# A Mamba layer with B·delta·u scaled and transposed instead of multiplied by diagonals, and a deformable layer without pair sums

**Profiler page.** One profiled execution on the slowest core, in us unless ns is written; L12 is line 12 of the kernel. 1 busy time (PEld: TensorE's weight loads), 2 busy tenths in 40 slices (PEclk: granted clock), 3 DMA queues, 4 the chain that ended last, 5 costly groups with the idle time before them and its releaser, 6 DMA issues. The chain is left out here.

```text
span 3708.8 us, 39711 instructions; the slowest of 8 cores (3658.2 to 3708.8 us)
## 1 busy us (share of the span) xinstructions
PE 3176.7 (86%) x15333; PEld 2134.4 (58%) x15333; DVE 1938.6 (52%) x1804; ACT 1235.3 (33%) x2313; POOL 2150.2 (58%) x1173
## 2 busy tenths in 40 slices
PE   2799999999999999999999999999887777487746
PEld 1565656666565666565666655666565565366644
DVE  3455455555554555545555545555455455365546
ACT  1444444444344444444444434444210111011101
POOL 0455455555445555545555545555478788778886
PEclk9899999999999999999999999999876787688768
DMA  6867668777667777756877766877455555546553
GB/s 162 116 128 161 111 111 111 124 146 146 135 111 112 111 150 149 141 111 111 111 134 144 154 119 111 111 112 151 131 151 169 154 168 168 166 131 176 166 172 115
DMA packets 457090, 506.44 MB, mean 137 GB/s; under 512 B 284331, under 2 KB 369478, under 8 KB 427206
## 3 DMA queue, kind: packets, MB, share of 16 engines
q1 hardware_dynamic: 406740, 345.32, 51.5%
q0 software_dynamic: 47360, 157.32, 14.6%
q10 hardware_dynamic: 2802, 1.25, 0.2%
HBM read 444.55 MB, written 59.26 MB: 136 GB/s over the span
## 5 line engine op out<-in xcount | busy, mean ns | idle before, releaser
L636 POOL TENSOR_TENSOR states_C<-states,C_rows 128x1024 f32<-128x1024 f32 x512 | 1202.5, 2352 | 1083.2 <-PE y L748 991.9
L835 DVE TENSOR_TENSOR_SCAN states<-dA,states_kept,scan_ring 128x512 f32<-128x512 f32 x960 | 1173.0, 1266 | 930.1 <-PE scan_ring L732 732.3
L732 PEld LDWEIGHTS scan_ring<-B_diagonals,delta_u_turned 128*128 128x128 f32 x7680 | 927.3, 192 | 225.9 <-issue 218.3
L732 PE MATMUL scan_ring<-B_diagonals,delta_u_turned 128*128 128x128 f32 x7680 | 940.3, 276 | 19.3 <-DMA B_diagonals<-diag_dram 19.3
L748 PE MATMUL y<-states_C,ident 128*128 128x512 f32 x2048 | 955.3, 594 | 0.0
L1014 POOL DMA_INDIRECT gathered<-table,index x576 | 779.3, 1353 | 218.6 <-issue 155.5
L567 ACT ACTIVATE dA<-delta,a_neg 128x512 f32<-128x512 f32 x960 | 634.7, 709 | 29.1 <-DVE states L835 28.7
L1089 PE MATMUL sampled_psum<-ident,pair_sums 128*128 128x128 f32 x2304 | 393.4, 332 | 208.9 <-issue 107.0
L748 PEld LDWEIGHTS y<-states_C,ident 128*128 128x128 f32 x2048 | 357.5, 191 | 318.9 <-issue 318.0
L1089 PEld LDWEIGHTS sampled_psum<-ident,pair_sums 128*128 128x128 f32 x2304 | 356.0, 239 | 249.2 <-issue 125.7
L1173 DVE TENSOR_TENSOR gathered<-gathered,wts 128x2048 f32<-128x2048 f32 x144 | 329.7, 2293 | 294.1 <-DMA gathered<-table,index 292.6
(11 more groups left out here) (124 smaller groups left out, 1654.0 us busy)
## 6 DMA issues: line engine op xcount, KB each, us to landing
C_rows<-bc_dram SPq DMA_DIRECT2D x128, 1024.0 KB, 13.6
B_diagonals<-diag_dram SPq DMA_DIRECT2D x96, 1024.0 KB, 8.2
table<-x_pixels SPq DMA_DIRECT2D x128, 256.0 KB, 16.4
B_diagonals<-diag_dram SPq DMA_DIRECT2D x32, 768.0 KB, 18.5
gathered<-table,index POOLq DMA_INDIRECT x576
gn_x<-in_x SPq DMA_DIRECT2D x8, 1024.0 KB, 11.7
x_tile<-in_x SPq DMA_DIRECT2D x32, 256.0 KB, 7.5
B_rows<-bc_dram SPq DMA_DIRECT2D x32, 256.0 KB, 16.9
```

The source lines that it names most:

```text
L636: nc.gpsimd.tensor_tensor(pr[:, i % RP, :, :], hs[:, i % RH, :, :], Cb[:, m:m + 1, :].to_broadcast([P, NH, T]), ALU.mult).then_inc(p_made, 1)
L732: last = pe.matmul(ring[:, (NH * i + h) % (NH * RS), b * P:(b + 1) * P], dut[:, U % 2, b, h * P:(h + 1) * P], diag[:, j, b, :], start=True ...
L835: dve.tensor_tensor_scan(hs[:, i % RH, h, :], decay, drive, kept[:, m, h:h + 1], ALU.mult, ALU.add).then_inc(scanned, 1)
```

**Timings so far.**

- time, 3 runs: 3731.45, 3754.66, 3929.12 us (median 3754.66)
- profiled execution: 3710.62 us, span 3708.8 us on core 1 (cores 3658.2 to 3708.8)
- TensorE busy: 3176.7 us, 86%
- GpSimd busy: 2150.2 us, 58%
- VectorE busy: 1938.6 us, 52%
- ScalarE busy: 1235.3 us, 33%
- DMA: 506.44 MB, mean 137 GB/s
- 1000 to 1600 us (layer 0): TensorE busy 570.59 us, ScalarE 257.31 us, VectorE 313.50 us, GpSimd 314.28 us, granted clock 0.97
- 3000 to 3300 us (layer 1): TensorE busy 199.93 us, GpSimd 230.49 us, granted clock 0.77
- layer 0, copy of 128x2 last states on ScalarE: 189 ns each
- layer 0, copy of 128x512 on ScalarE: 595 ns each
- landing of the four table stores of a tile (256 KB each): 16.4 us

**Task.**

```python
# layer 0: x = x + mamba(group_norm(x)), C = 128 channels, L = 128*128 pixels, d_inner = 256, 16 states
xz = layer_norm(xn) @ W_in.T;  xin, z = split(xz)
u = silu(causal_conv4(xin) + conv_b)                    # (L, 256)
dt, Bm, Cm = split(u @ W_xproj.T)                       # 8, 16 and 16 columns
delta = softplus(dt @ W_dt.T + b_dt)
h[n] = exp(delta * A[n]) * h_before[n] + (delta * u) * Bm[n]   # a scan along L, for each state n
y = sum_n h[n] * Cm[n] + u * D
out = (y * silu(z)) @ W_out.T

# layer 1: x = x + deform_conv(group_norm(x)), 3x3 taps
offset = conv3x3(xn, offset_w);  mask = sigmoid(conv3x3(xn, mask_w))
# for each pixel and tap: four corners at the shifted place, bilinear weights times mask, then
out = sum over taps of weight[tap] @ sampled[tap]
```

**Modification.** In layer 0, B is turned too, so that with pixels on partitions B of a state is one number for each partition. For 13 states dut (the turned delta·u) is scaled by it, for 8 states by ScalarE (four activations of 128x256) and for 5 by VectorE (one operation of 128x1024), and TensorE turns the result into the ring by transposes. The other three (0, 5, 10) are products on GpSimd. The diagonals and their memory traffic are gone. The sum over states goes by transposes as well, into a y with pixels on partitions, which ScalarE copies and TensorE turns back. The last column of each scan is kept by a DMA on the SyncE queue in place of a ScalarE copy. In layer 1, VectorE's pair sums are gone and TensorE adds all four corners; the offsets are computed with channels as output (9 matmuls of 512 pixels in place of 36 of 27 columns) and turned; the first slabs load earlier. Positions of the other operations in the order are shifted.

```diff
-DIRECT = (8,)
-MADE = tuple(m for m in range(NS) if m not in DIRECT)
+ON_POOL = (0, 5, 10)
+TURNED = tuple(m for m in range(NS) if m not in ON_POOL)
+BY_ACT = (1, 3, 4, 7, 8, 12, 13, 15)
+BY_GPS = ()
+BY_DVE = (2, 6, 9, 11, 14)
+SP_AT = {"store_bc": 7, "direct": 8, "store_x1": 12, "store_table": 14, "reload": 1}
+GROUP_AT = {8: 0, 9: 1, 12: 2, 16: 3}
...
-                where = bass.AP(diag_dram, 0, ((TB * P, NS), (P, TB), (NS * TB * P + 1, P)))
-                with nc.allow_non_contiguous_dma(reason="diagonals"):
-                    sp.dma_start(where, xdbl[R:R + NS, :].rearrange("n (b t) -> n b t", b=TB)).then_inc(diag_stored, 16)
...
-                sp.dma_start(diag[:, js[0]:js[-1] + 1, :, :], diag_dram.ap()[:, first:last + 1, :, :])\
-                    .then_inc(d_landed[g], 16)
...
+            def keep(i):
+
+                sp.wait_ge(scanned, NH * (i + 1))
+                with nc.allow_non_contiguous_dma(reason="last states"):
+                    sp.dma_start(kept[:, i % NS, :], hs[:, i % RH, :, T - 1]).then_inc(h_kept[i % RH], 16)
...
+            def scale(U, m):
+
+                j = U * NT + TURNED.index(m)
+                act.wait_ge(bt_ready, U + 1)
+                act.wait_ge(dut_ready, 2 * (U + 1))
+                wait(act, dbu_out, NH * (j + 1 - RD))
+                for b in range(TB):
+                    last = nc.scalar.activation(dT[:, j % RD, b, :], dut[:, U % 2, b, :], ACT.Identity,
+                                                scale=bt[:, U % 2, b, R + m:R + m + 1])
+                last.then_inc(by_act, 1)
...
-            def keep(i):
-                act.wait_ge(scanned, NH * (i + 1))
-                nc.scalar.activation(kept[:, i % NS, :], hs[:, i % RH, :, T - 1], ACT.Copy).then_inc(h_kept, 1)
...
-                        last = pe.matmul(ring[:, (NH * i + h) % (NH * RS), b * P:(b + 1) * P],
-                                         dut[:, U % 2, b, h * P:(h + 1) * P], diag[:, j, b, :], start=True, stop=True)
+                        last = pe.transpose(ring[:, (NH * i + h) % (NH * RS), b * P:(b + 1) * P],
+                                            dT[:, j % RD, b, h * P:(h + 1) * P], K["ident"][:, :])
                     last.then_inc(dbu_out, 1)
...
-                for h in range(NH):
-                    last = pe.matmul(y[:, h, :], K["ident"][:, :], pr[:, i % RP, h, :], start=False, stop=m == NS - 1)
+                for b in range(TB):
+                    for h in range(NH):
+                        last = pe.matmul(yt[:, b, h * P:(h + 1) * P], pr[:, i % RP, h, b * P:(b + 1) * P],
+                                         K["ident"][:, :], start=False,
+                                         stop=m == NS - 1 and b % 2 == 1 and h == 1, is_transpose=True)
                 last.then_inc(p_used, 1)
...
+            def whole_y(U):
+
+                pe.wait_ge(y_copied, 2 * (U + 1))
...
+                for h in range(NH):
+                    for b in range(TB):
+                        last = pe.transpose(work[:, h, b * P:(b + 1) * P], y_pix[:, b, h * P:(h + 1) * P], K["ident"][:, :])
+                last.then_inc(y_whole, 1)
...
             def scan(U, m):
                 i = U * NS + m
                 dve.wait_ge(dA_ready, i + 1)
-                wait(dve, h_kept, i + 1 - RH)
+                if 0 <= i - RH < (NU - 1) * NS:
+                    dve.wait_ge(h_kept[i % RH], 16 * (i // RH))
...
+                rows = bt[:, U % 2, :, R + m:R + m + 1].to_broadcast([P, TB, DI])
+                dve.tensor_tensor(dT[:, j % RD, :, :], dut[:, U % 2, :, :], rows, ALU.mult).then_inc(by_dve, 1)
...
                 for r in range(ROWS):
-                    for q in range(2):
-                        last = pe.matmul(vp[:, tap % RV, r * W:(r + 1) * W], S[:, tap % RS, r, q * C:(q + 1) * C],
-                                         K["ident"][:, :], start=q == 0, stop=q == 1)
+                    for q in range(4):
+                        last = pe.matmul(vp[:, tap % RV, r * W:(r + 1) * W], G[:, tap % RG, r, q * C:(q + 1) * C],
+                                         K["ident"][:, :], start=q == 0, stop=q == 3)
...
-                dve.tensor_tensor(S[:, tap % RS, :, :], g[:, :, 0:2 * C], g[:, :, 2 * C:4 * C], ALU.add)\
-                    .then_inc(added, 1)
```

More of the change, by code:

```diff
@@ L298, in _, with turned_by, counted, mamba_block @@
             link(dve.tensor_copy(M["shift"][:, :], shift_psum[:, 0:1]))
-def made_by(i):
+def turned_by(i):
     U, m = divmod(i, NS)
[L304 to L313, removed]
+    return U * NT + sum(s <= m for s in TURNED)
+def counted(states, U, m):
+    return U * len(states) + sum(s <= m for s in states)
+def mamba_block(nc, A, slabs, bc_dram, table, K, M):
     RA, RS, RH, RP = 4, 2, 4, 5
-    RX, RU = 4, 2
+    RX, RU, RZ, RD = 4, 2, 3, 4
     with ExitStack() as ctx:
@@ L454, in _ @@
                 load_group(0, g)
-            sp.dma_start(K["w_off"][:, :, :], A["w_off"]).then_inc(layer1_loaded, 16)
+            with nc.allow_non_contiguous_dma(reason="columns in another order, once"):
+                sp.dma_start(K["w_off"][:, :, 0:KK], A["w_off"][:, :, 2 * KK:NO]).then_inc(layer1_loaded, 16)
+                sp.dma_start(K["w_off"][:, :, KK:NO], A["w_off"][:, :, 0:2 * KK]).then_inc(layer1_loaded, 16)
             sp.dma_start(K["base"][:, :, :], A["base"]).then_inc(layer1_loaded, 16)
@@ L459, in _ @@
             for U in range(NU + 1):
[L460 to L474, removed]
+                for m in range(NS):
+                    if U + 1 < NU:
+                        keep(U * NS + m)
+                        if m == SP_AT["store_bc"]:
+                            store_bc(U + 1)
+                        if m == SP_AT["direct"]:
+                            load_direct(U + 1)
+                        if m in GROUP_AT:
+                            load_group(U + 1, GROUP_AT[m])
+                    if 0 < U < NU and NS + m in GROUP_AT:
+                        load_group(U, GROUP_AT[NS + m])
+                    if U > 1 and U - 2 + RX < NU and m == SP_AT["reload"]:
+                        reload_x(U - 2)
+                    if U > 0:
+                        if m == SP_AT["store_x1"]:
+                            store_x1(U - 1)
+                        if m == SP_AT["store_table"]:
+                            store_table(U - 1)
             for U in range(NU - RX, NU):
                 sp.wait_ge(x1_stored[U % RX], x1_stored_by(U))
-            sp.wait_ge(layer1_loaded, 48)
+            sp.wait_ge(layer1_loaded, 64)
         @block.scalar
@@ L583, in _ @@
                 for m in range(NS):
-                    i = U * NS + m
+                    if m in BY_ACT:
+                        scale(U, m)
                     step(U, m)
[L586 to L590, removed]
+                    if 0 < U and U + 1 < NU:
+                        if m == ACT_AT["square"]:
+                            square(U + 1)
+                        if m == ACT_AT["root"]:
+                            root(U + 1)
+                            keep_hist(U + 1)
+                    if U > 0 and m == ACT_AT["copy_y"]:
+                        copy_y(U - 1)
                     if U + 1 < NU:
@@ L628, in direct, with scale, scale_ahead @@
                                         ALU.mult).then_inc(dbu_made, 1)
+            def scale(U, m):
+                j = U * NT + TURNED.index(m)
+                pool.wait_ge(bt_ready, U + 1)
+                pool.wait_ge(dut_ready, 2 * (U + 1))
+                wait(pool, dbu_out, NH * (j + 1 - RD))
+                for b in range(TB):
+                    last = nc.gpsimd.tensor_scalar(dT[:, j % RD, b, :], dut[:, U % 2, b, :],
+                                                   bt[:, U % 2, b, R + m:R + m + 1], None, ALU.mult)
+                last.then_inc(by_gps, 1)
+            def scale_ahead(U, m):
+                V, s = divmod(U * NS + m + AHEAD, NS)
+                if V < NU and s in BY_GPS:
+                    scale(V, s)
             def times_c(U, m):
@@ L640, in _ @@
             delta_u(0)
+            for j in range(ND):
+                direct(0, j)
+            for s in range(AHEAD):
+                if s in BY_GPS:
+                    scale(0, s)
             for U in range(NU):
                 for m in range(NS):
-                    for j in range(ND):
-                        if m == DIRECT[j] - 4:
-                            direct(U, j)
+                    scale_ahead(U, m)
                     times_c(U, m)
@@ L648, in _ @@
                         delta_u(U + 1)
+                    for j in range(ND):
+                        if U + 1 < NU and m == POOL_AT["direct"] + j:
+                            direct(U + 1, j)
         @block.tensor
@@ L686, in project_x, with turn_b @@
                 last.then_inc(x_dbl_out, 1)
+            def turn_b(U):
+                pe.wait_ge(x_dbl_ready, U + 1)
+                for b in range(TB):
```

(82 more changed lines are left out.)

305 lines of the change are left out of this document (161 added, 144 removed).

**Effect.** Change in run time: -11.4%.

The kernel after takes 3306.58 us (median of 5 runs, 3280.08 to 3370.82), against 3731.45 us before (3713.15 to 3929.12). The ratio is 0.886, with a 95% interval of 0.879 to 0.893: 11% faster. In some executions the cores of one half of the chip are granted a lower clock and take some per cent longer, as in the one of 3929.12 us, and the ratio leaves these out. The prediction was 3140 us with a range from 2970 to 3340.

The account below looks back on a forecast made before the run. TensorE was taken to bound layer 0, busy 570.59 of 600 us. Tiles of 61 to 62 us instead of 80.4 save about 590 us over 32 tiles: 3745 - 590 - 15 = 3140 us, range 2970 to 3340.

Parts of the forecast that it names:

- TensorE's saving: Layer 0: TensorE drops 54.4 us of multiplications per tile for 25.2 us of transposes, saves about 28 us, needs about 49 to 52.
- The new tile time: Layer 0: four engines within 10% of each other; a tile goes from 80.4 us to 61 to 62 us.
- 12 to 13 us of waiting: Layer 0: a tile takes 61 to 62 us, not the sum of 49, partly from waits for kept states behind other transfers.
- the price of one operation: Layer 0, VectorE: five scalings per tile near 1.2 us each, within about 49 us of work.
- the sum of busy times: Layer 0, per tile: TensorE about 49 to 52 us, VectorE about 49, GpSimd 47, ScalarE about 46.
- Kept states on the DMA queue: Layer 0: kept-state DMAs queue behind table stores that take 16.4 us to land; some waiting per tile comes from this.
- The way to a slower kernel: Four kept states cost 20 us, a tile 80 us; with TensorE's low clock in layer 1 about 3850 us; slower: chance 0.03.
- Layer 1: Paced by GpSimd's gathers of 1.35 us with 0.34 us between; taken as unchanged, 15 us less at the change of layers.

**Why the prediction was right in its direction and 5% too low.**

**TensorE's saving: right, and the cause of the gain.** The main cause of the measured 11% is that TensorE moves blocks by transposes in place of multiplications. It was said that TensorE bounds layer 0 and that transposes at half the price of multiplications take 28 us per tile off it. Eight 128x128 float32 transposes take 0.88 us from start to start, eight multiplications 1.79 to 1.89 us. With the transposes alone made ordinary multiplications by the identity matrix, and all else of the change kept, layer 0 ended at 2699.0 us, where it had ended at 2698.8 us before the change and ends at 2306.3 us after it. So all 392 us of layer 0's gain, of 424 us in all, hang on the cheaper form on TensorE. TensorE's busy time per tile went from 76.3 to 52.5 us, forecast as 49 to 52. Leaving out the diagonals' memory traffic, which took the DMA share from 0.70 to 0.32 in the run with ordinary multiplications, brought nothing by itself. The Trainium skill says in "Perfetto Trace Analysis", Transposes, that a logical transpose should be issued as one and not as a standard multiplication; the traces here agree, 0.11 us against 0.22 us before the change for each 128x128 block.

**The new tile time: the step that failed.** The prediction added up the busy time of each engine (49 us for the busiest), put 12 to 13 us of waiting on top, without working these out, and said 61 to 62 us. The tile takes 68.3 us: VectorE is busy 52.3 us of it (forecast 49), TensorE 52.5, GpSimd 51.0 (47) and ScalarE 46.8 (46), and the waiting on top is 16 us. A tile was to save 18.4 us (590 us over 32 tiles) and saved 12.3 us (392 us over 32); the missing 6.1 us a tile are the 198 us by which layer 0's gain fell short. Two things were wrong in it.

First, the price of one operation. VectorE's scaling was priced at 1.2 us from the pair sums of layer 1. It takes 2.31 us, 5.5 us more per tile. Where GpSimd is idle at its start it does take 1.20 us; beside a GpSimd product it takes 2.42 us, and the product that began during a scaling takes 3.19 us in place of 2.36. These two lines of the kernel after, VectorE and GpSimd, overlap; GpSimd was idle when the first began:

```profile
1363.44 1.20 DVE L943 TENSOR_TENSOR dBu_turned<-delta_u_turned,x_dbl_turned 128x1024 f32<-128x1024 f32 x1
```

```profile
1363.66 3.19 POOL L698 TENSOR_TENSOR states_C<-states,C_rows 128x1024 f32<-128x1024 f32 x1 [0.76 <-DVE states L933]
```

The Trainium skill states in "GPSIMD Engine Reference", Specifications, that GpSimd shares its SBUF interfaces with VectorE and contends with VectorE instructions that have two SBUF inputs. The traces agree: the scaling has two, and stretches; the scans take one of their inputs from PSUM and stayed at 1.26 us.

Second, and of more weight, the sum of busy times was the wrong rule. With all of VectorE's scalings left out (11.5 us of its work) the tile lost 2.3 us and was still 66.0 us, so their price explains at most a third of the 6.8 us between 61.5 and 68.3. With all of ScalarE's left out (11.7 us of its busy time) it lost nothing. With six of TensorE's multiplications of 512 columns left out (three of the four taps of the convolution, 5.2 us at the 0.86 us that one takes at a granted clock of 1.00), it lost 4.6 us, although TensorE was only 77% busy. So a chain across the engines' fixed orders paces the tile: scan of state 3, decay of state 5 into the PSUM ring, gate functions, convolution, transposes of state 6, scan of state 6. It was 10.29 us from the first convolution to the transposes, and 5.88 us with one tap; VectorE's wait for them fell by the same 4.4 us, from 8.89 to 4.47 us, and the tile by 4.6 us. VectorE also waits 6.1 us once a tile before delta, for ScalarE's softplus; that this is a like chain is only in part shown. Moving the gate functions earlier in ScalarE's order turned the first wait into one for state 5's decay (up to 7.6 us) and took 1.9 us off the tile; moving delta as well brought the tile to 64.9 us and the kernel to 3182 us, a ratio of 0.831. With one tap and no VectorE scalings the tile was 61.4 us. What each wait would be worth if it went altogether stays open: none of the runs removed one without lengthening another.

**Kept states on the DMA queue: a worry that did not come true.** The way to a slower kernel was that the copy of each last state would queue behind table stores of 16.4 us. The copies land in 1.9 us, the table stores now in 3.4 us, and in the waits from 1000 to 2000 us no scan waits for them. So the part of the 12 to 13 us of waiting that was put down to these copies did not come either.

**Layer 1: right on the slowest core, for the wrong reason.** It was taken as unchanged, paced by gathers of 1.35 us, with 15 us less at the change of layers; the slowest core gained 32 us. But the gathers fell to 0.95 us, and cores 4 to 7 finish layer 1 in 822 us in place of 962 to 1002. The change also moved the bilinear weights from SBUF to PSUM, which the lines of the diff do not show and the prediction left out. With these weights put back to SBUF, nothing else, the gathers were at 1.34 us and layer 1 at 979 us on core 4. So the part of 1.35 us above 0.95 had been contention with VectorE's operations that have both inputs in SBUF, and the prediction took the whole for the gather's own price. TensorE then became the limit; its granted clock in layer 1, 0.77 before, was 1.00 on core 4 and 0.95 on core 1. On cores 0 to 3 it pauses within streams of multiplications, for which see below, and gives most of the gain back; the time is that of the slowest core. What the other parts of layer 1's change (pair sums, offsets, earlier loads) are worth each was not measured. Had all cores run layer 1 like core 4, the slowest span would have been about 2306 + 822 = 3128 us, near the forecast, but by another way than forecast.

**What to carry to other kernels.**

When the full engine is relieved, don't take the next busiest engine's sum as the new time: follow one tile in the timeline and look for the chain "engine A waits for B's slot, B's next work stands behind A's" through the fixed orders. Here 4.4 us off the chain took 4.6 us off the tile, while 11.5 us off VectorE took 2.3 us and 11.7 us off ScalarE nothing. Price an operation by the place of its inputs and by what GpSimd does meanwhile: a VectorE operation with two SBUF inputs cost twice as much beside GpSimd work, and one operand moved to PSUM made gathers 30% shorter. And issue data movement through TensorE as transposes: here a 128x128 block took 0.11 us so, and 0.23 us as a multiplication by the identity matrix.

**What was not expected of the hardware.**

In layer 1 one half of the chip (cores 0 to 3 in the profiled run) is slower when TensorE would be busy all the time: core 1 takes 156 us more than core 4. TensorE stops within a run of equal multiplications, at a granted clock of mostly 1.00, and waits for nothing that the trace shows; the kernel has no wait between the multiplications of one tap. Core 1 of the kernel after, one tap:

```profile
2609.70 2.50 PE L1209 MATMUL sampled_psum<-ident,gathered 128*128 128x128 f32 x20
2612.50 0.27 PE L1209 MATMUL sampled_psum<-ident,gathered 128*128 128x128 f32 x1 [0.30 <-issue]
2613.96 1.40 PE L1209 MATMUL sampled_psum<-ident,gathered 128*128 128x128 f32 x11 [1.19 <-issue]
```

Such pauses are up to 3.0 us long. In the run with the gate functions earlier it was cores 4 to 7 (3244.6 us at most, against 3075.5 us on cores 0 to 3), and in the kernel before and in the run with the weights in SBUF the two halves agree within 1.5%. The pauses are there in the latter too, on cores 0 to 3 alone (39.5 us on core 1 and 85.5 us on core 3 from 2320 to 3000 us), while cores 4 to 7 wait 52 to 74 us for weighed gathers there. What stops TensorE stays open.

The clock of TensorE shows in the chain too: after TensorE had idled 6.3 us, the granted clock over the first four taps (1342.30 to 1347.40 us) was 0.69, a mean between its levels of 1.2 and 2.4 GHz, and they took 5.24 us, where the second four, at 1.00, took 3.60 us.
